# Weight lookup: bit-1 masks in PSUM, the full pieces' low part on POOL, silu two leaves later

## What was changed

The masks of bit 1 move from SBUF to an unused part of the PSUM bank `ps_b`, written as int32 instead of int16. The subtract of the low part of the nine full pieces moves from VectorE to POOL, which waits for all masks of the next piece. Bit 0 gets a semaphore of its own. The masks of bit 2 of the next piece and of bit 0 of the one after it are taken before the copy by bit 3 instead of after it. On ScalarE silu comes behind six of the eight leaves instead of four.

```diff
--- before.py
+++ after.py
@@ -72,10 +72,11 @@
 
         packed = sb("packed", [P, 7 * WJ], U8)
         idx_sb, bit0 = ([packed[:, n * WJ:(n + 1) * WJ] for n in at] for at in ((2, 0), (3, 1)))
-        bits = [packed[:, n * WJ:(n + 1) * WJ] for n in (4, 5, 6)]
         lut_in = sb("lut_in", [P, 16])
         lut_d = sb("lut_d", [P, 8])
         ps_g, ps_u, ps_a, ps_b = ps("ps_g"), ps("ps_u"), ps("ps_a"), ps("ps_b")
+
+        bits = [ps_b[:, P:P + WJ // 4].bitcast(U8), *(packed[:, n * WJ:(n + 1) * WJ] for n in (5, 6))]
         ps_d = [ps(f"ps_d{c}") for c in range(CC)]
         ps_dec = ps_b[:, 0:B * 2 * CC].rearrange("p (b n) -> p b n", b=B)
 
@@ -95,6 +96,7 @@
         held = {n: sem(f"held_{n}") for n in ("act", "dve", "pool", "pe", "sp")}
 
         idx_in = [sem(f"idx_in{p}") for p in range(2)]
+        bit0_ready = sem("bit0_ready")
         masks_ready = sem("masks_ready")
         leaves_ready = sem("leaves_ready")
         pairs_done = sem("pairs_done")
@@ -319,7 +321,7 @@
                     g, odd, m = n // 4, 1 - n % 4 // 2, 1 - n % 2
                     if n == 0:
                         act.wait_ge(v["lut_diff"], 1)
-                        act.wait_ge(v["masks_ready"], 1)
+                        act.wait_ge(v["bit0_ready"], 1)
                         act.wait_ge(S["base1_ready"], CC)
                     if n == 4:
                         act.wait_ge(S["num_sum"], U - 2)
@@ -681,8 +683,9 @@
 
     dve.wait_ge(v["idx_in"][j % 2], 16 * (j // 2 + 1))
     dst = v["bit0"][j % 2] if b == 0 else v["bits"][b - 1]
-    V.tensor_scalar(dst.bitcast(I16), v["idx_sb"][j % 2].bitcast(I16), 0x101 << b, None,
-                    ALU.bitwise_and).then_inc(v["masks_ready"], 1)
+    as_int, ones = (I32, 0x1010101) if b == 1 else (I16, 0x101)
+    V.tensor_scalar(dst.bitcast(as_int), v["idx_sb"][j % 2].bitcast(as_int), ones << b, None,
+                    ALU.bitwise_and).then_inc(v["bit0_ready" if b == 0 else "masks_ready"], 1)
 
 
 FULL = FJ - 2
@@ -867,7 +870,7 @@
             for c in range(CC):
                 sp.wait_ge(x1_first[c], 32)
             for j in range(2, FJ):
-                sp.wait_ge(masks_ready, 4 * (j - 1))
+                sp.wait_ge(masks_ready, 3 * (j - 1))
                 load_idx(v, sp, j)
             load_k(0)
             load_k(1)
@@ -970,16 +973,17 @@
                     act.wait_ge(S["base1_ready"], CC * (turn - 2) + c + 1)
                 nc.scalar.activation(xh[:, c, :], base1[:, c, :], ACT.Copy).then_inc(S["x_hi"], 1)
 
-            def leaves(p, g):
+            def leaves(p, g, odds=(1, 0)):
                 j, cols = columns_of(p)
-                act.wait_ge(masks_ready, 4 * j + 1)
+                act.wait_ge(v["bit0_ready"], j + 1)
                 both = pair_blocks(ring, p, g)
-                for odd in (1, 0):
+                for odd in odds:
                     for m in (1, 0):
                         if p >= 2 or odd or g == 1:
                             act.wait_ge(*freed(p, g, odd, m))
                         ins = leaf(nc, v, both[odd][:, m, :], bit0[j % 2][:, cols], 2 * g + m, odd)
-                ins.then_inc(leaves_ready, 1)
+                if 0 in odds:
+                    ins.then_inc(leaves_ready, 1)
 
             def high(p):
                 j, cols = columns_of(p)
@@ -1002,10 +1006,12 @@
             for p in range(NP):
                 if p + 1 < NP:
                     leaves(p + 1, 0)
+                if p + 1 < NP:
+                    leaves(p + 1, 1, (1,))
                 if 1 <= p <= J0:
                     silu_early(p - 1)
                 if p + 1 < NP:
-                    leaves(p + 1, 1)
+                    leaves(p + 1, 1, (0,))
                 else:
                     silu_of(J0)
                 high(p)
@@ -1115,7 +1121,16 @@
                     if c in ON_POOL[r]:
                         input_low(r + 1, c)
 
+            def weight_low(p):
+
+                pool.wait_ge(weight_hi, p + 1)
+                pool.wait_ge(masks_ready, 3 * (p + 2))
+                G.tensor_tensor(wl[p], pair_blocks(ring, p, 0)[0][:, 0, :], wh[p].bitcast(F32),
+                                ALU.subtract).then_inc(weight_lo, 1)
+
             begin_round(pool, "pool", 1)
+            for p in range(FULL):
+                weight_low(p)
             cap(0)
             low(0)
             weigh(0)
@@ -1383,7 +1398,7 @@
                 j, cols = columns_of(p)
                 even, odd = pair_blocks(ring, p, g)
                 dve.wait_ge(leaves_ready, 2 * p + g + 1)
-                dve.wait_ge(masks_ready, 4 * j + 2)
+                dve.wait_ge(masks_ready, 3 * j + 1)
                 mask = bits[0][:, cols]
                 V.copy_predicated(even, mask[:, None, :].to_broadcast([P, 2, mask.shape[1]]), odd).then_inc(pairs_done, 1)
 
@@ -1405,25 +1420,26 @@
                 ahead = j + 1 < FJ
                 first, second = pair_blocks(ring, p, 0)[0], pair_blocks(ring, p, 1)[0]
                 select(p, 0)
-                if p >= 1:
+                if p >= FULL + 1:
                     low(p - 1)
                 select(p, 1)
                 dve.wait_ge(pairs_done, 2 * p + 2)
-                dve.wait_ge(masks_ready, 4 * j + 3)
+                dve.wait_ge(masks_ready, 3 * j + 2)
                 mask = bits[1][:, cols]
                 V.copy_predicated(first, mask[:, None, :].to_broadcast([P, 2, mask.shape[1]]),
                                   second).then_inc(fours_done, 1)
                 if ahead and p == last_piece(j):
                     take_bit(V, v, dve, j + 1, 1)
+                    dve.wait_ge(fours_done, p + 1)
+                    take_bit(V, v, dve, j + 1, 2)
+                    if j + 2 < FJ:
+                        take_bit(V, v, dve, j + 2, 0)
                 dve.wait_ge(fours_done, p + 1)
-                dve.wait_ge(masks_ready, 4 * j + 4)
+                dve.wait_ge(masks_ready, 3 * j + 3)
                 V.copy_predicated(first[:, 0, :], bits[2][:, cols], first[:, 1, :]).then_inc(weight_full, 1)
                 if ahead and p == last_piece(j):
-                    take_bit(V, v, dve, j + 1, 2)
                     dve.wait_ge(weight_full, p + 1)
                     take_bit(V, v, dve, j + 1, 3)
-                    if j + 2 < FJ:
-                        take_bit(V, v, dve, j + 2, 0)
                 if 1 <= p <= J0 - 1 or p == J0 + 1:
                     hidden_early(p - 1 if p < J0 else J0 - 1)
             low(NP - 1)
```

## What the kernel has to compute

```python
def _ghost_linear(x, idx, lut):
    w = lut[idx]                       # idx in 0..15, lut has 16 values
    return jnp.einsum('bsh,oh->bso', x, w)
gate = _ghost_linear(x, gate_idx, lut)     # 1376 x 512 indices
up = _ghost_linear(x, up_idx, lut)
h = jax.nn.silu(gate) * up
return _ghost_linear(h, down_idx, lut)
```

## The kernel as it stood

| | |
|---|---|
| median of 3 runs | 656.14 us (656.02 to 656.74) |
| the profiled execution: its time, its span | 656.75 us, 655.0 us |
| TensorE matmul busy | 558.5 us (85%) |
| VectorE busy | 530.7 us (81%) |
| ScalarE busy | 409.5 us (63%) |
| POOL busy | 259.2 us (40%) |
| leaves, ScalarE, 104 | 144.2 us |
| selects by bit 1, VectorE, 26 | 81.1 us |
| copies by bit 2, VectorE, 13 | 41.4 us |

### Profiler output for the unedited kernel

How to read it: one execution, slowest core, us unless ns; L and a number is a source line. 1 busy time by engine, 2 the same in 40 slices (tenths; PEclk the granted TensorE clock), 3 DMA queues, 4 the chain that set the end, 5 groups by cost and what they waited for, 6 DMA issues and landing times.

```text
span 655.0 us, 6178 instructions
## 1 busy us (share of the span) xinstructions
PE 558.5 (85%) x2030; PEld 376.0 (57%) x2030; DVE 530.7 (81%) x610; ACT 409.5 (63%) x494; POOL 259.2 (40%) x191
## 2 busy tenths in 40 slices
PE   5898988932498888898599999887999999999998
PEld 2343434311354544554278887665788766788886
DVE  6999999789999999999688699789999979411112
ACT  6567557969899999878566674564677457211111
POOL 5895876340000000002266686565898464000000
PEclk9998998975798998999789999997999999999999
DMA  8000000020000000000402020224210010500001
GB/s 272 28 2 1 32 32 2 0 76 13 13 13 12 13 12 12 13 0 17 140 22 81 16 66 17 66 62 148 81 58 23 18 65 33 192 1 0 1 1 64
DMA packets 16383, 28.03 MB, mean 43 GB/s; under 512 B 2464, under 2 KB 4000, under 8 KB 16352
## 3 DMA queue, kind: packets, MB, share of 16 engines
q1 hardware_dynamic: 16352, 27.65, 13.0%
HBM read 19.25 MB, written 8.39 MB: 42 GB/s over the span
## 4 chain that ended last, share of the span: by engine, by line
PE 28%; DVE 25%; issue 12%; ACT 6%; POOL 6%; DVEq 0%; ACTq 0%; POOLq 0%
PE ps_u L1151 10%; PE ps_d L1192 9%; PE ps_g L1151 8%; DVE ring L1388 8%; ACT ring L703 3%; DVE ring L1420 3%; DVE wl L1393 2%; POOL packed L1085 2%; DVE s_rounds L1278 2%; POOL packed L1089 1%; POOL km_rounds L1073 1%; DVE s_rounds L1269 1%; DVE packed L684 1%; DVE ps_u L1260 1%; ACT L907 1%
## 5 line engine op out<-in xcount | busy, mean ns | idle before, releaser
L703 ACT ACTIVATE ring<-packed,lut_in,lut_d 128x1536 f32<-128x1536 uint8 (+1 forms) x104 | 144.2, 1459 | 16.0 <-DVE ring L1388 16.0
L1151 PE MATMUL ps_g<-xh,wh 128*128 128x512 f32 x144 | 62.6, 435 | 56.5 <-DVE wl L1393 47.6
L1065 POOL TENSOR_SCALAR ek_rounds<-kb_rounds 128x512 f32<-128x512 f32 x16 | 26.0, 1623 | 160.0 <-DMA kb_rounds<-in_k 158.8
L1388 DVE COPY_PREDICATED ring<-packed,ring 128x3072 f32<-128x3072 uint8 (+1 forms) x26 | 81.1, 3122 | 0.8 <-PEq L221 0.8
L1260 DVE TENSOR_TENSOR ps_u<-act_h,ps_u 128x512 f32<-128x512 f32 x35 | 24.2, 691 | 68.4 <-PE ps_u L1151 68.2
L946 ACT ACTIVATE hh<-ps_u 128x512 fp32r<-128x512 f32 x35 | 20.9, 597 | 83.1 <-DVE ps_u L1260 83.1
L1151 PEld LDWEIGHTS ps_g<-xh,wh 128*128 128x128 f32 x144 | 29.2, 202 | 72.0 <-DVE wl L1393 54.2
L907 ACT ACT_TABLE_LOAD x48 | 61.6, 1283 | 0.8
L1151 PE MATMUL ps_g<-xh,wl 128*128 128x512 f32 x144 | 60.2, 418 | 0.0
L1151 PE MATMUL ps_g<-xl,wh 128*128 128x512 f32 x144 | 59.8, 416 | 0.0
L1151 PE MATMUL ps_u<-xh,wh 128*128 128x512 f32 x144 | 57.9, 402 | 1.2 <-DVE hl L1265 1.2
(11 more groups left out here) (238 smaller groups left out, 1384.9 us busy)
## 6 DMA issues: line engine op xcount, KB each, us to landing
kb_rounds<-in_k SPq DMA_DIRECT2D x16, 256.0 KB, 2.7
packed<-in_idx SPq DMA_DIRECT2D x11, 192.0 KB, 2.3
kb_first<-in_k SPq DMA_DIRECT2D x8, 256.0 KB, 4.2
xb_first<-in_x SPq DMA_DIRECT2D x8, 256.0 KB, 4.7
base_rounds<-in_x SPq DMA_DIRECT2D x8, 256.0 KB, 3.4
xs_rounds<-x_scratch SPq DMA_DIRECT2D x8, 256.0 KB, 3.0
y<-xs_rounds SPq DMA_DIRECT2D x8, 256.0 KB, 2.1
xs_rounds<-in_x SPq DMA_DIRECT2D x8, 256.0 KB, 2.8
```

The costliest lines, as they stand in the source:

```text
L703: return nc.scalar.activation(dst, bit0, ACT.Identity, bias=v["lut_in"][:, 2 * n:2 * n + 1], scale=v["lut_d"][:, n:n + 1])
L1065: G.tensor_scalar(ek[u % 2], kb[u % 2], KMAX, None, ALU.min).then_inc(S["k_capped"], 1)
L1151: ins = nc.tensor.matmul(out, w[at][:, a], m[:, c, :], start=c == 0 and n == 0, stop=c == CC - 1 and n == 2)
L1388: V.copy_predicated(even, mask[:, None, :].to_broadcast([P, 2, mask.shape[1]]), odd).then_inc(pairs_done, 1)
```

## Timing with the edit

The kernel now needs 1.4% less time.

The changed kernel takes 647.19 us (median of 4 runs, 646.22 to 647.68) against 656.21 us before (656.02 to 656.74). The ratio is 0.9859, with a 95% interval of 0.9842 to 0.9877: 9.0 us, or 1.4%, faster. The profiled execution has a span of 644.9 us against 655.0 us, so the two profiled executions lie 10.1 us apart, 1.1 us more than the medians.

The account below looks back on a forecast made before the run. VectorE was taken to set the lookup's pace, with ScalarE close beside it after the change. Gains of about 8.4, 1.5 and 1 us made 11, and 656.1 - 11 = 645; the forecast was 645.5 us, range 642 to 653.

Parts of the forecast that it names:

- VectorE's period of 15.98 us would shrink to about 14.6: Lookup pieces 1 to 8: without the subtract VectorE needs 14.32 to some 14.5 us, ScalarE 14.4; estimate 14.6, 1.4 less.
- POOL would take 3.6 to 3.9 us and have slack: Low-part subtract of 1536 columns on POOL, from 237.06 to near 241; 4.3 us of slack before the product of the hidden piece.
- The 4.3 us of slack: Lookup: TensorE finished gate and up at 229.95, the product began at 234.27, so POOL's subtract could come 4.3 us later.
- The way to a slower kernel: Lookup: POOL kept from memory during selects even with PSUM masks; some 3 us wait per piece, about 669 us; slower 0.10.
- Silu two leaves later would keep ScalarE from waiting: ScalarE in the lookup: silu behind two more leaves avoids a wait for the later gate; no size given.
- The sum of 11 us: Lookup gain: six steady pieces about 8.4 us, the first two 1.5 together, the ninth piece 1.
- All on the path, since the rounds start after the last low part: From lookup to rounds: the whole 11 us saved in the lookup shortens the kernel, 656.1 to 645 us.

## Review

### Why the prediction was right, and where its sum was off

In the lookup, VectorE merges nine full pieces and four half pieces of the weights; a piece runs from its first predicated copy by bit 1 (a select) to the next piece's. The rounds are the scans and matmuls that follow the lookup.

I forecast 645.5 us (642 to 653), faster. The kernel takes 647.19 us, so direction and size hold: it is 9.0 us faster, where the sum had 11. The forecast also lies 0.4 us above what the sum gives (656.1 - 11), and I had no reason for that. The main cause is that the low-part subtract left VectorE, which sets the pace of the lookup. With everything else of the change kept and only the subtract back on VectorE, the kernel takes 658.7 us, and 647.2 us with it on POOL.

**VectorE's period of 15.98 us would shrink to about 14.6.** Right: undisturbed pieces take 14.6 to 14.7 us. VectorE is busy throughout them, and ScalarE's wait for the first select fell from 1.50 to between 0.2 and 0.3 us in the steady pieces, so a further cut on VectorE alone would soon meet ScalarE.

**POOL would take 3.6 to 3.9 us and have slack.** Its subtract takes 3.46 us, a little less than estimated, and ends 0.17 us before VectorE's copy by bit 2. The 4.3 us of slack that I counted was the slack of the product of hidden values, counted before the subtract came later; 1.3 us of it are left. The nearer bound was that copy: in the kernel with the subtract done twice POOL ran 1.54 us into it and it took 5.08 us instead of about 3.7.

**The way to a slower kernel was that POOL is kept from memory beside a select; I gave "slower" one chance in ten.** The effect is real where the mask lies in SBUF. With the bit-1 masks put back there, POOL's row grew to 5.55 us, the two selects from 7.12 to 10.37 us, pieces 2 to 8 to between 17.6 and 18.7 us, and the kernel took 674.3 us (one run). With the mask in PSUM the subtract took 3.46 us beside the selects in all nine pieces. So the mask's place is what lets the change gain 9 us instead of losing 18, though in itself it makes the kernel no faster. The Trainium skill, in "SBUF — State Buffer", section "SBUF: two separate sides", describes this as an exclusive lock on a port pair that POOL and VectorE share, which a VectorE operation with two SBUF inputs takes against a POOL operation that reads SBUF; whichever starts first holds it for its whole instruction. These traces agree: POOL started about 2.2 us before a select ended and its row was 2.1 us longer, and the select behind it was longer by about the subtract.

**Silu two leaves later would keep ScalarE from waiting.** Right, and worth more than I thought, though I put no number on it. With silu back at its old place the kernel takes 659.1 us, slower than before any change. ScalarE then waited for gate in all nine pieces, 19.7 us in all. So the subtract's move pays only together with this one.

**The sum of 11 us.** For pieces 3 to 8 I had 8.4 us; they gave 7.23. Of the gap, 0.55 us was one piece in which the clock fell to 1.2 GHz within gate and the product had to wait; most of the rest is 14.68 instead of 14.6 us per piece. The kernel before had pieces with such a clock too (mean 0.89), and they took no longer than others, since its product started 4.3 us after up was done at full clock: the change uses up most of the margin that hid a slow gate. Pieces 1 and 2 gave 1.98 us instead of 1.5, the half pieces 1.13 instead of 1. Piece 0, which I left out, lost 0.35 us. That makes 10.0 us of lookup.

**"All on the path, since the rounds start after the last low part" held for the lookup; that the rounds keep their length did not.** They start 10.0 us sooner, counted from the first select, but in the profiled execution they took 1.63 us longer. Two stretches of TensorE ran at 1.2 GHz where they had run at 2.4: in the one around 406 us it did 12 matmuls against 19 in 4 us, and after the idle time at 428 to 435 us gate needed 0.63 us more. The work and the waits around them are those of before, only earlier. The Trainium skill, in "TensorE: Matmul & The Clock Gate", section "What's actually happening", says that the monitor behind this runs freely, without regard to the kernel's start; the traces agree in so far as equal work with an equal pause met another clock. Whether this loss belongs to the change is not shown. From the first scan to the end, the six profiled kernels took 333.9 to 335.6 us; with silu back at its old place and POOL still doing the subtract it was 334.1 us, so the subtract on POOL does not by itself make the rounds longer.

**Why the new masks and their order cost 0.35% with the subtract on VectorE.** Read from the rows of one piece, not from runs of their own: the masks of a piece take 0.22 us more, the copy by bit 3 takes 0.15 us more until the next operation starts, the copy by bit 2 0.06 us more, and the selects 0.12 us less, 0.31 us in all. The masks' part comes with their place and not with int32: with the bit-1 mask written as int32 to SBUF three masks take 0.80 us from the first start to the copy behind them, as long as three int16 masks did, and with it in PSUM 1.01 us. Behind the copy by bit 3 the next mask now waits for that copy's end.

**What stays open.** Why the first select started 1.74 us sooner in the profiled execution, and whether the 1.63 us in the rounds would come again.

### What to carry to other kernels

Moving an operation off the engine that sets the pace gains its whole duration only if the engine that takes it can run at the same time: look at which operands both read from SBUF, and put a small one (here a mask of 1536 bytes per partition) into PSUM if that frees them. The handed-over operation is slower (3.46 us for 1.73), so everything behind it shifts, and each consumer in a fixed program order (here silu) has to be moved as far; without that the change lost 3 us instead of gaining 9. Count slack to the nearest thing that the late operation can disturb, here the next copy, and not only to its data's last reader, and leave room for matmuls at 1.2 GHz: slack that is used up no longer hides them.

### What the runs showed of the hardware

- A POOL subtract of 1536 columns takes 3.45 to 3.47 us in all nine pieces beside VectorE's predicated copies with the mask in PSUM, and 4.43 to 9.03 us in the kernel with the mask in SBUF.
- The exclusion works both ways, where the mask is in SBUF: POOL waits for a copy that is under way, and a copy that starts during POOL's operation ends later by 0.8 us (overlap 0.8 us) or 1.3 us (overlap 1.54 us). The blocked time shows as a longer row, not as idle time.
- It is not only the copies: in the kernel with the subtract done twice, two int16 mask operations on SBUF took 3.36 us beside POOL's second subtract, against 0.60 us elsewhere.
- A predicated copy of 3072 columns is hardly shorter with the mask in PSUM. As means of seven pieces with the subtract on VectorE, from start to start, the first select takes 3.49 us with either place, the second 3.71 us with the mask in PSUM and 3.78 us with it in SBUF. Writing the mask delays the next operation by 0.48 us where it goes to PSUM as 384 int32, against 0.26 us where it goes to SBUF as 768 int16.
- TensorE's granted clock fell to 1.2 GHz in pieces that did the same work, with about the same pause, as others at 2.4 GHz: after 1.93 us of idle time before gate in one piece of the changed kernel, against 1.83, 1.91 and 1.97 us in neighbours that stayed at 2.4 GHz; with the subtract done twice the pause was 2.56 us in two pieces, and the clock fell in one of them and stayed in the other.
